# Gates of a routed feed-forward block: copied over the partitions by DMA instead of spread by matmuls

### What is the reference?

```python
# y: 16 sequences x 512 tokens x 128;  16 heads of 64;  16 routed experts of 64, 2 shared
x = y + attention(layernorm(y))                      # softmax(q k^T / 8) v, Wo, biases
def ffn(x):                                          # on layernorm(x)
    up_s   = einsum('th,seh->tse', xt, shared_up)
    shared = einsum('tse,she->th', gelu(up_s), shared_down)
    probs  = softmax(xt @ router_w.T)                # 16 per token
    gate   = the 4 largest of probs, the others 0
    up_r   = einsum('th,reh->tre', xt, routed_up)
    act    = gelu(up_r) * gate[:, :, None]
    return shared + einsum('tre,rhe->th', act, routed_down)
out = x + ffn(layernorm(x))
```

### What was edited?

ScalarE copies the turned gates to SBUF as they are (f32, 16 partitions, `gate_row`). For each chunk two DMAs, issued from SyncE, read one row of 2 KB each and write it to 64 partitions (128 KB written by each). VectorE multiplies with `gate_all` in SBUF. The 16 matmuls, `sel`, the split in a high and a low part, and the gates' place in PSUM are gone.

```diff
-        gateT = sb("gateT", [P, B, N], BF16)
+        gate_row = sb("gate_row", [NE, B, N], F32)
+        gate_all = sb("gate_all", [P, B, RC, N], F32)
...
-        sel = sb("sel", [P, RC, P], BF16)
...
+        gate_in = [[sem(f"gate_in{b}_{c}") for c in range(RC)] for b in range(B)]
...
+            for b in range(B):
+                sp.wait_ge(S["gTh_ok"], b + 1)
+                for c in range(RC):
+                    for h in range(2):
+                        sp.dma_start(gate_all[h * DH:(h + 1) * DH, b, c, :],
+                                     gate_row[2 * c + h:2 * c + h + 1, b, :].unsqueeze(1).broadcast_to([1, DH, N])).then_inc(gate_in[b][c], 16)
...
             def gate_hi(b):
-                act.wait_ge(S["gate_zero"], 1)
                 act.wait_ge(S["gT"], b + 1)
-                act.activation(gateT[0:NE, b, :], ps_m[0:NE, 1 - b, :], ACT.Copy).then_inc(S["gTh_ok"], 1)
+                act.activation(gate_row[:, b, :], ps_m[0:NE, 1 - b, :], ACT.Copy).then_inc(S["gTh_ok"], 1)
...
-            def gate_lo(b):
-                dve.wait_ge(S["gTh_ok"], b + 1)
-                nc.vector.tensor_tensor(gateT[32:32 + NE, b, :], ps_m[0:NE, 1 - b, :], gateT[0:NE, b, :],
-                                        ALU.subtract).then_inc(S["gTl_ok"], 1)
...
             def activate(k):
                 b, c = divmod(k, CH)
-                i = b * RC + c - 1
                 dve.wait_ge(S["gelu"], k + 1)
-                dve.wait_ge(S["gbc"], i + 1)
+                dve.wait_ge(gate_in[b][c - 1], 32)
                 if k >= 3:
                     dve.wait_ge(S["down"], k - 2)
-                nc.vector.tensor_tensor(a32[:, k % 3, :], gl[:, k % RING, :], ps_o[:, i % 2, :], ALU.mult).then_inc(S["act_ok"], 1)
+                nc.vector.tensor_tensor(a32[:, k % 3, :], gl[:, k % RING, :], gate_all[:, b, c - 1, :], ALU.mult).then_inc(S["act_ok"], 1)
...
-            def spread_gates(k):
-                b, c = divmod(k, CH)
-                i = b * RC + c - 1
-                if c > 0:
-                    if i >= 2:
-                        pe.wait_ge(S["act_ok"], i - 1)
-                    mm(ps_o[:, i % 2, :], sel[:, c - 1, :], gateT[:, b, :], start=True, stop=True).then_inc(S["gbc"], 1)
```

More of the change, by code:

```diff
@@ L32 @@
               gates1=3, gates2=4, gates3=10, gates4=11, x1=0, stats0=1, stats1=2, stats2=6, ln=0,
-              ln_lo=0, diff=0, bias=0, small=10, gate_lo=2)
+              ln_lo=0, diff=0, bias=0, small=10)
 PE_FIRST = dict(proj_k=14, proj_q=15, proj_v=None)
@@ L156, in preln_layer @@
         ps_m = pb("ps_m", [P, 2, N])
-        names = """ident selz gate_zero w_hi_ok w_lo_ok w_lo_pool warm_ok b_in rw_in rw_ok bv_ok b_turned b_out_ok
+        names = """ident w_hi_ok w_lo_ok w_lo_pool warm_ok b_in rw_in rw_ok bv_ok b_turned b_out_ok
             pinit var_ok ln_chain rstd_ok shift_ok xn_first xn_dve xn_ok xT xT_hi_ok xT_lo_ok x1T_in
@@ L162, in preln_layer @@
             x1_turned x1_ok logits diff_ok rexp_ok gate_chain gates_ok
-            gT gTh_ok gTl_ok up gelu gbc act_ok al_ok al_dve down out_ok stored""".split()
+            gT gTh_ok up gelu act_ok al_ok al_dve down out_ok stored""".split()
         S = {n: sem(n) for n in names}
         y_in = [sem(f"y_in{b}") for b in range(B)]
+        gate_in = [[sem(f"gate_in{b}_{c}") for c in range(RC)] for b in range(B)]
         w_in = [sem(f"w_in{k}") for k in range(len(groups))]
@@ L296, in _ @@
             pool_weights_lo(2)
[L298 to L305, removed]
             for x in range(X):
@@ L320, in _ @@
                         rstd_of(1 + x // PAIRS)
-                if x == PAIRS:
-                    make_selection()
             def chunk_lo(k):
@@ L702, in _ @@
                                 route_gates(0, part)
-                    if x == PAIRS + 7 and at == place["gate_lo"]:
-                        gate_lo(0)
                     if x == X - 1 and at % 2 == 1 and s in DVE_P_LO:
@@ L759, in _ @@
             activate(8)
-            gate_lo(1)
             activate(10)
@@ L1084, in _ @@
             turn_o()
-            pe.wait_ge(S["gTl_ok"], 1)
-            spread_gates(1)
-            spread_gates(2)
             up(4)
@@ L1091, in _ @@
             up(5)
-            spread_gates(3)
             turn_x1(1)
@@ L1095, in _ @@
             up(6)
-            spread_gates(4)
             down(2)
             up(7)
-            spread_gates(5)
             down(3)
-            spread_gates(6)
             turn_ln(3)
@@ L1104, in _ @@
             down(4)
-            spread_gates(7)
             route(1)
@@ L1108, in _ @@
             up(9)
-            spread_gates(8)
             down(6)
@@ L1116, in _ @@
             down(8)
-            pe.wait_ge(S["gTl_ok"], 2)
-            spread_gates(10)
-            spread_gates(11)
             down(9)
@@ L1123, in _ @@
             down(10)
-            spread_gates(12)
             for k in range(11, 14):
@@ L1127, in _ @@
                 down(k)
-                spread_gates(k + 2)
             for k in range(14, K_ALL):
                 down(k)
-                if k + 2 < K_ALL:
-                    spread_gates(k + 2)
 def build_program(nc, shapes):
```

### What does the profiler show before the change?

The page is one execution under the profiler, slowest core; times in us unless marked ns, Lnnn a source line. Parts: engine busy times, 40 slices in busy tenths (PEclk is TensorE's granted clock), DMA queues, the critical chain, the costliest instruction groups (busy, mean ns, idle before and its releaser), DMA issues.

```text
span 230.4 us, 6426 instructions; the slowest of 8 cores (228.3 to 230.5 us)
## 1 busy us (share of the span) xinstructions
PE 217.7 (94%) x2656; PEld 121.5 (53%) x2656; DVE 182.7 (79%) x301; ACT 136.9 (59%) x247; POOL 176.0 (76%) x176
## 2 busy tenths in 40 slices
PE   7888999999999999999999989999998999999993
PEld 2322466555656566566555555556555557444430
DVE  3496799997999797978979998888898736587464
ACT  2665866758775677576646564956464457538430
POOL 1399889897979798889899987877778964375551
PEclk9997999999999999999999999999999999999999
DMA  6891000000000000000000000000000000000011
GB/s 133 254 305 63 3 3 1 6 0 3 3 0 3 3 3 0 3 1 3 3 0 3 3 1 3 0 3 3 1 3 3 0 3 3 0 0 4 1 46 46
DMA packets 4109, 5.28 MB, mean 23 GB/s; under 512 B 624, under 2 KB 2288, under 8 KB 4080
## 3 DMA queue, kind: packets, MB, share of 16 engines
q1 hardware_dynamic: 3520, 4.72, 7.0%
q10 hardware_dynamic: 560, 0.15, 0.3%
HBM read 4.35 MB, written 0.52 MB: 21 GB/s over the span
## 4 chain that ended last, share of the span: by engine, by line
PE 63%; DVE 23%; issue 6%; ACT 5%; POOL 1%; POOLq 0%; DVEq 0%; ACTq 0%
PE ps_s L861 14%; DVE mx L577 8%; PE ps_o L853 5%; PE ps_o L854 5%; PE ps_o L855 5%; PE ps_z L826 4%; PE ps_m L786 4%; PE ps_m L790 3%; PE ps_m L787 3%; PE ps_s L869 3%; DVE o_sb L588 3%; PE ps_o L939 3%; PE ps_m L891 3%; ACT p L429 3%; DVE q_lo L565 2%
## 5 line engine op out<-in xcount | busy, mean ns | idle before, releaser
L313 POOL TENSOR_TENSOR p_lo<-p 128x512 bf16<-128x512 f32 x126 | 133.3, 1081 | 26.7 <-ACT p L429 26.7
L429 ACT ACTIVATE p<-ps_s 128x512 f32<-128x512 f32 x128 | 69.7, 594 | 57.6 <-PE ps_s L861 30.4
L577 DVE TENSOR_REDUCE mx<-ps_z 128x2 bf16<-128x1024 f32 x61 | 74.5, 1221 | 8.3 <-PE ps_z L826 8.1
L853 PE MATMUL ps_o<-vt,p 128*128 128x65 bf16 x512 | 56.2, 193 | 0.6 <-DVE o_sb L588 0.4
L853 PEld LDWEIGHTS ps_o<-vt,p 128*128 128x128 bf16 x512 | 47.6, 97 | 16.3 <-issue 5.2
L854 PE MATMUL ps_o<-vt,p 128*128 128x64 bf16 x512 | 56.2, 195 | 0.0
L855 PE MATMUL ps_o<-vt,p_lo 128*128 128x65 bf16 x512 | 55.8, 192 | 0.0
L854 PEld LDWEIGHTS ps_o<-vt,p 128*128 128x128 bf16 x512 | 47.7, 97 | 5.6
L855 PEld LDWEIGHTS ps_o<-vt,p_lo 128*128 128x128 bf16 x512 | 47.8, 99 | 0.0
L861 PE MATMUL ps_s<-q_hi,kt 64*128 64x512 bf16 x128 | 25.2, 391 | 2.5 <-ACT p L429 1.7
L861 PE MATMUL ps_s<-q_lo,kt 64*128 64x512 bf16 x128 | 24.6, 380 | 0.0
(11 more groups left out here) (158 smaller groups left out, 374.5 us busy)
## 6 DMA issues: line engine op xcount, KB each, us to landing
w<-w SPq DMA_DIRECT2D x12, 256.0 KB, 8.5
x1T<-yT SPq DMA_DIRECT2D x1, 512.0 KB, 9.8
outT<-o_st SPq DMA_DIRECT2D x4, 128.0 KB, 1.9
y_tok<-y SPq DMA_DIRECT2D x1, 256.0 KB, 10.0
y_tok<-y SPq DMA_DIRECT2D x1, 128.0 KB, 2.7
y_tok<-y ACTq DMA_DIRECT2D x1, 128.0 KB, 3.3
w<-w SPq DMA_DIRECT2D x1, 128.0 KB, 8.3
b_col<-b_cols ACTq DMA_DIRECT2D x1, 12.5 KB, 4.5
```

The lines of the kernel that those rows point to most:

```text
L313: nc.gpsimd.tensor_tensor(p_lo[:, h, kc, :], p32[:, h, kc, :], p_hi(h, kc), ALU.subtract).then_inc(S["plo_ok"], 1)
L429: act.activation(p32[:, h, kc, :], ps_s[:, s % 2, :], ACT.Exp, scale=SCALE).then_inc(S["exp_ok"], 1)
L577: nc.vector.tensor_reduce(mx[:, x % 2, :, t], max_banks(x, t)[:, :, :], AX.X, ALU.max).then_inc(S["max_ok"], 1)
L853: mm(d, ph, vh, start=(kc == 0 and t == 0), stop=False, skip_group_check=True)
```

### What were the times without the change?

| what | value |
| --- | --- |
| time, median of 3 runs | 232.25 us (232.04 to 232.48) |
| the profiled execution | 232.27 us; spans of its cores 228.3 to 230.5 us, the page shows the slowest |
| granted clock of TensorE, mean by core | 0.993 to 1.000 of 2.4 GHz |
| busy share of the span | TensorE 94%, VectorE 79%, GpSimd 76%, ScalarE 59% |
| PE busy in 202 to 212 us, 212 to 218 us, 218 to 224 us, 224 to 231 us | 9.48 us, 6.00 us, 6.00 us, 2.69 us |
| VectorE busy in the same stretches | 8.89 us, 2.34 us, 3.66 us, 3.27 us |
| DMA busy share, second to 34th of the 40 slices after the loads | about 0 |

### What was expected?

The prediction took the copies' source reads as the likely limit: 187 us start + 16 x 9.5 us a chunk + 4 us for the last product to its store + 2 us from span to time make 345 us, range 229 to 415 us.

### What happened to the run time?

Slower: a run takes 42.9% more time than it did.

| | before | after |
| --- | --- | --- |
| time, median | 232.26 us (232.04 to 232.48) | 331.93 us (331.10 to 332.48) |
| ratio to before | | 1.429, 95% interval 1.427 to 1.432 |
| spans of the cores | 228.3 to 230.5 us | 327.4 to 330.1 us |
| first and last product with the gates (`activate`) starts | 199.5 us, 225.2 us | 199.1 us, 324.8 us |
| first and last copy is issued | | 184.8 us, 309.1 us |

A forecast was written before the change was run, and what follows sets the result against it.

The forecast's parts named there:

- A source row limits the copies.: Gate copies: each reads one partition 64 times, so a limit at the source was held likely, between 0.84 and 13.8 us a chunk.
- The size: 9.5 us a chunk.: Both copies of a chunk, 256 KB written: 9.5 us, placed between two bounds, nearer the slow one.
- The slow bound: Copies at a sixteenth of the loads' 305 GB/s, 19 GB/s: 13.8 us a chunk, the 16 chunks ending at 408 us.
- the two copies of a chunk may overlap: Reason for a time below the slow bound, which counts one port's share while a pair's copies may overlap.
- The fast bound: Copies at the 305 GB/s of the loads: 0.84 us for a chunk of 256 KB written.
- The 16 chunks come one after another in one queue.: SyncE's queue: the 16 chunks' copies run one after another from 187 us.
- With copies that keep up, I would gain about 2 us: Last 32 us: if the source row is read at full rate, only the matmuls' saving is left, 230.3 us.
- TensorE's saving: From 198.1 to 224.7 us: taking out 16 spreading matmuls of 0.22 us frees 3.5 us at most, about 1.5 us hidden.
- The first product of sequence 1 at about 215.5 us, as now.: Sequence 1, with DMAs that keep up: copies start at 213.1 us, first product at about 215.5 us.
- The multiply "towards 1.03 us".: VectorE's multiply goes from 0.68 us towards 1.03 us, its SBUF-only form beside a busy GpSimd.

### Why the time rose by 43%, and what of the prediction held

The forecast was 345 us (229 to 415 us), slower with a chance of 0.78; 331.9 us were measured. The main cause is the one it named: every copy reads one SBUF partition 64 times, and the DMA engines get only 31 GB/s that way, so a chunk of gates (256 KB written) takes 8.4 us, and the 16 chunks one after another keep the queue busy from 184.8 to 324.7 us. With the copies reading 64 different partitions instead, and the same bytes, destinations and queue, the kernel took 233.31 us: 98.6 of the 99.7 us are the source's.

- **"A source row limits the copies."** Right, and sharpened: the limit is of a group of neighbouring partitions. With every copy reading partitions 0 to 3 a chunk took 10.8 us and the kernel 365.04 us; with partitions 0, 4, 8 and 12 it was 2.69 us and 243.73 us. It counts bytes: with gates of half the size a chunk took 4.0 us and the kernel 262.84 us. The Trainium skill, "SBUF — State Buffer", section "Door 1: The DMA port swizzle", puts partitions 0 to 3 on one port and 0, 4, 8 and 12 on four; by that rule, the factor of 4.0 between those two runs agrees. Its figure of 27.2 GB/s for a port agrees with the 26 to 28 GB/s of the changed kernel while its copies read one group; four neighbours in every copy gave 24.
- **The size: 9.5 us a chunk.** Mis-sized by an eighth; it measured 8.4 us. The forecast let the last copy land at 339 us, and it landed at 324.7 us, 14 us earlier; it counted 4 us from there to the end of the span and 2 us from the span to the time, and these were 5.4 us and 1.8 us. That the size came so near is in part luck. The forecast chose it between 0.84 us, at the 305 GB/s of the loads, and 13.8 us, at a sixteenth of that, 19 GB/s. The slow bound was too slow: one group alone gave 27 GB/s. And the reason for a time below it, that the two copies of a chunk may overlap, is not what the runs show: both rows of a chunk lie in one group of four, and the rate rises from 27 to 39 to 49 GB/s only where copies of two groups are under way, at every second chunk. (The fast bound is 0.86 us rather than 0.84, with a KB of 1024 bytes as in the page; nothing hangs on it.)
- **"The 16 chunks come one after another in one queue."** Right, though not a matter of course. The routing of sequence 1 stands behind the seventh product of sequence 0 in VectorE's order, so the slow copies delayed it too: its gates were in SBUF at 253.8 us instead of 213.1 us. The last copies of sequence 0 were just landing then (the product with them began at 254.9 us), so that the queue had hardly a gap.
- **"With copies that keep up, I would gain about 2 us" (230.3 us).** Wrong: with the source spread over 64 partitions the kernel took 233.31 us, 1.1 us more than before. The step that failed is what the multiply from SBUF costs. I had VectorE's multiply rise from 0.68 to at most 1.03 us, and took TensorE's saving, 16 matmuls fewer, as left over. With both inputs in SBUF the multiply and GpSimd's `a_lo` (the low part of the product) take turns: the multiplies took 0.90 us on average and up to 1.45 us, VectorE's own `a_lo` 1.41 us instead of 0.69, and TensorE waited 3.9 us for GpSimd's result. With the multiply reading PSUM instead, waiting for the same copies, the kernel took 231.18 us, 0.64% less than before (0.33 to 0.95%), so this exchange costs 2.1 us between the medians. The Trainium skill, "SBUF — State Buffer", section "Who interferes with whom", says that a VectorE instruction with two SBUF inputs contends with a GpSimd instruction that reads SBUF; the 0.90 against 0.68 us agree.
- **"The first product of sequence 1 at about 215.5 us, as now."** Right for copies at full rate: 215.35 us with the multiply from PSUM and 215.87 us with it from SBUF, against 215.38 us before. The copies' pace behind it, 1.3 us a chunk, is that of TensorE without them as well and costs nothing; waiting for the first and for the last copies does. Without copies and without waiting for these gates at all the kernel took 228.69 us.
- **The multiply "towards 1.03 us".** Not in the changed kernel itself, where it took 0.69 us: with 8.4 us between two multiplies, GpSimd's `a_lo` of 1.04 us is done before the next one starts.

So the removal of the matmuls was worth something (without them and without copies the kernel took 3.6 us less than before, part of it from the gates' wait that falls away too), but even with a fast source it was spent on waiting for the first and last copies and on the turns between VectorE and GpSimd.

### What carries over to other kernels?

A DMA that spreads one row over many partitions is priced by its source, not by its bytes at the rate of the loads: here 31 GB/s from one partition, against 205 GB/s when as many partitions were read as written. If the page shows DMA engines 80 to 90% busy at a tenth of the GB/s of the loads, look at which partitions the transfers touch; partitions that lie four apart gave four times the rate of four neighbours. And before an operand moves from PSUM to SBUF, look whether the instruction's other input lies in SBUF too and GpSimd is busy beside it: here that alone cost about 2 us over 16 multiplies.

### What did the runs show of the hardware?

- One source partition read 64 times by each copy gave 31 GB/s with rows of 2 KB and 33 GB/s with rows of 1 KB; partitions 0 to 3 read 16 times each gave 24 GB/s; 0, 4, 8 and 12 gave 97 GB/s; 64 partitions read once each 205 GB/s (218 to 222 us).
- In the changed kernel the rate was 26 to 28 GB/s while the copies under way read one group of four partitions, and 39 to 49 GB/s where they came from two, at every second chunk. With it go uneven steps between products, from 5.8 to 9.9 us within sequence 0. A kernel in which all chunks read one single partition wasn't tried.
- VectorE's 128x512 multiply with both inputs in SBUF took 0.69 us alone and up to 1.45 us beside GpSimd's `a_lo` of 1.04 us; with one input in PSUM it took 0.68 us beside it.
- SyncE is held 4.85 us in an issue when the queue is full, and 0.46 us when it is not. The issue of a copy at full rate took 0.60 us (median): even then 16 copies keep SyncE for over 10 us, and the first store of the output was issued only after them, at 223.1 us, instead of 219.5 us before.
